# The inverse list of a mixture-of-experts stage in the order of the expert tiles, and ScalarE marking the places

### What is the reference?

```python
E, D, H, TOP_K = 8, 256, 512, 2
logits = jnp.einsum('bsd,de->bse', input, Wg)
probs = jax.nn.softmax(logits, axis=-1)
top_vals, top_idx = jax.lax.top_k(probs, TOP_K)
top_vals = top_vals / jnp.sum(top_vals, axis=-1, keepdims=True)
onehot = jax.nn.one_hot(top_idx, E, dtype=input.dtype)
mask = jnp.sum(onehot, axis=2)
scores = jnp.sum(onehot * top_vals[..., None], axis=2)
xm = input[None] * jnp.moveaxis(mask, -1, 0)[..., None]
h = jax.nn.relu(jnp.einsum('ebsd,edh->ebsh', xm, W1) + b1[:, None, None, :])
y = jnp.einsum('ebsh,ehd->ebsd', h, W2) + b2[:, None, None, :]
out = jnp.sum(y * jnp.moveaxis(scores, -1, 0)[..., None], axis=0)
...
x = _layernorm(x + out, axis=-1)
```

### What was edited?

The sum of products is turned round: the columns of places are now on the partitions (`high_hot` is now the left operand and `low_hot` the right). ScalarE copies the sum out of PSUM (`by_place`). VectorE compares the column number of each expert tile with the partition number (`wanted`), and one more product, `by_place` with `wanted`, gives a list of 39 columns in the order of the tiles. `from_row` and `to_row` hold these; the gather and the scatter of tile i read column i of them directly, and `pick`, `from_now`, `to_now` and the lookup in `down_bias` are gone. The squares of `low_hot` of the first two groups move from GpSimd to ScalarE, and the marks and sums go by five parts (`MARKED`) in place of three groups. The marks of `high_hot` leave `place` for a function `mark` of their own, called at later steps.

```diff
         low_i = carve(2 * NT).bitcast(mybir.dt.int32).rearrange("p (k t) -> p k t", k=2)
         upto_high = carve(P)
         low_hot, high_hot = (carve(2 * NT * P).rearrange("p (k t q) -> p k t q", k=2, q=P) for _ in range(2))
-        to_row, from_row = (carve(COLUMNS).bitcast(mybir.dt.uint32) for _ in range(2))
-        to_now, from_now = (carve(2).bitcast(mybir.dt.uint32) for _ in range(2))
+        to_row, from_row = (carve(SLOT_TILES).bitcast(mybir.dt.uint32) for _ in range(2))
+        by_place, wanted = carve(P), carve(SLOT_TILES)
         assert pos[0] <= YT_AT
 
...
@@ -314,6 +313,8 @@
         LAG = 3
 
         GROUPS = [(0, 5), (5, 10), (10, NT)]
+
+        MARKED = [(0, 0, 3), (0, 3, 5), (1, 5, 10), (2, 10, 13), (2, 13, NT)]
...
@@ -541,28 +543,23 @@
             nc.gpsimd.affine_select(out=earlier, in_=ones, compare_op=ALU.is_ge, fill=0.0, base=-1,
                                     pattern=[[1, P]], channel_multiplier=-1).then_inc(s_tri, 1)
 
-            for g, (t0, t1) in enumerate(GROUPS[:-1]):
-                pool.wait_ge(placed, g + 1)
-                shape = [P, 2, t1 - t0, P]
-                apart = low_hot[:, :, t0:t1]
-                link(nc.gpsimd.tensor_tensor(apart, upto.unsqueeze(1).unsqueeze(1).broadcast_to(shape),
-                                             low[:, :, t0:t1].unsqueeze(3).broadcast_to(shape), ALU.subtract))
-                nc.gpsimd.tensor_tensor(apart, apart, apart, ALU.mult).then_inc(squared, 1)
-
             def gather(i, s):
 
-                pool.wait_ge(from_picked, i + 1)
+                if i == 0:
+                    pool.wait_ge(rows_known, 1)
                 if i >= 2:
                     pool.wait_ge(xs_t, i - 1)
                 pool.indirect_dma_start(out=xs_in[:, s], out_offset=None, in_=x_norm[:, :],
-                                        in_offset=bass.IndirectOffsetOnAxis(ap=from_now[:, s:s + 1], axis=0)).then_inc(xs_loaded[s], 16)
+                                        in_offset=bass.IndirectOffsetOnAxis(ap=from_row[:, i:i + 1], axis=0)).then_inc(xs_loaded[s], 16)
 
             def store_results(i, s):
                 pool.wait_ge(y_biased, i + 1)
-                if i >= 1:
+                if i == 0:
+                    pool.wait_ge(rows_known, 2)
+                else:
 
                     pool.wait_ge(ys_stored[1 - s], (i + s) * 8)
-                pool.indirect_dma_start(out=y_token[:, :], out_offset=bass.IndirectOffsetOnAxis(ap=to_now[:, s:s + 1], axis=0),
+                pool.indirect_dma_start(out=y_token[:, :], out_offset=bass.IndirectOffsetOnAxis(ap=to_row[:, i:i + 1], axis=0),
                                         in_=y_out[:, s], in_offset=None).then_inc(ys_stored[s], 16)
 
             pool.wait_ge(x_stored, 16 * NT)
...
@@ -691,6 +688,17 @@
                 nc.scalar.activation(q2t[:, a, 512 * ch:512 * (ch + 1)], psum[:, 6 + a, :], ACT.Identity,
                                      bias=bias_col[:, 2, a:a + 1]).then_inc(q2_evac, 1)
 
+            def square_low(g, t):
+                if t == GROUPS[g][0]:
+                    act.wait_ge(placed, g + 1)
+                for k in range(2):
+                    nc.scalar.activation(low_hot[:, k, t], upto, ACT.Square, bias=low[:, k, t:t + 1], scale=-1.0
+                                         ).then_inc(squared, 1)
+
+            def relu_low(t0, t1):
+                act.wait_ge(squared, 2 * t1)
+                nc.scalar.activation(low_hot[:, :, t0:t1], low_hot[:, :, t0:t1], ACT.Relu, bias=1.0, scale=-1.0).then_inc(low_done, 1)
+
             def proj_copies(stage):
...
+                    if stage == 1 and NT <= t < NT + MARKED[0][2]:
+                        square_low(0, t - NT)
+                    elif stage == 1 and t == NT + MARKED[0][2]:
+                        relu_low(*MARKED[0][1:])
...
@@ -737,19 +749,12 @@
 
             proj_copies(1)
 
-            for g, (t0, t1) in enumerate(GROUPS):
-                apart = low_hot[:, :, t0:t1]
-                if g < len(GROUPS) - 1:
-                    act.wait_ge(squared, g + 1)
-                else:
-                    act.wait_ge(placed, g + 1)
-                    for k in range(2):
-                        for t in range(t0, t1):
-                            nc.scalar.activation(low_hot[:, k, t], upto, ACT.Square, bias=low[:, k, t:t + 1], scale=-1.0
-                                                 ).then_inc(squared, 1)
-                    act.wait_ge(squared, g + 2 * (t1 - t0))
-                nc.scalar.activation(apart, apart, ACT.Relu, bias=1.0, scale=-1.0).then_inc(low_done, 1)
-
+            for g, t0, t1 in MARKED[1:]:
+                for t in range(t0, t1):
+                    square_low(g, t)
+                relu_low(t0, t1)
+            act.wait_ge(rows_summed, 1)
+            nc.scalar.copy(by_place, psum[:, 1, 0:P]).then_inc(rows_kept, 1)
 
             act.wait_ge(lg_sub, 1)
...
@@ -991,13 +996,6 @@
                     cross_norm((j - LAG) // 8)
 
 
-            def pick(i, s):
-
-                at = dve.value_load(tile_place[0:1, bass.ds(i, 1)], min_val=0, max_val=COLUMNS - 1)
-                if not (isinstance(i, int) and i < 2):
-                    dve.wait_ge(xs_loaded[s], (i - s) * 8)
-                nc.vector.tensor_copy(from_now[:, s:s + 1], from_row[:, bass.ds(at, 1)]).then_inc(from_picked, 1)
-
             number_of = e_rows[:, 0].unsqueeze(1)
...
                 link(nc.vector.tensor_tensor(high[:, :, ts], rows[:, 5:7, ts], low[:, :, ts], ALU.subtract))
                 nc.vector.scalar_tensor_tensor(out=value[:, :, ts], in0=low[:, :, ts], scalar=-4.0, in1=result_row[:, :, ts],
                                                op0=ALU.mult, op1=ALU.add).then_inc(placed, 1)
+
+            def mark(g):
+
                 dve.wait_ge(placed, g + 1)
-                for t in range(t0, t1):
+                for t in range(*GROUPS[g]):
                     for k in range(2):
                         nc.vector.tensor_scalar(high_hot[:, k, t], upto_high, high[:, k, t:t + 1], value[:, k, t:t + 1],
                                                 ALU.is_equal, ALU.mult).then_inc(high_done, 1)
@@ -1057,6 +1058,12 @@
                         choose(g)
                     if t == rank_step(g):
                         place(g)
+                if t == rank_step(0) + 1:
+                    mark(0)
+                if t == GROUPS[-1][1] + 7:
+                    mark(1)
+                if t == rank_step(2):
+                    mark(2)
...
-            link(nc.vector.tensor_copy(tile_place[:, 0:SLOT_TILES], tile_row[:, 0:SLOT_TILES]))
+            nc.vector.tensor_scalar(wanted, tile_row[:, 0:SLOT_TILES], lane, None, ALU.is_equal).then_inc(tiles_wanted, 1)
             nc.vector.tensor_copy(tile_expert[:, 0:SLOT_TILES], tile_e[:, 0:SLOT_TILES]).then_inc(tiles_known, 1)
 
-            dve.wait_ge(rows_summed, 1)
-            nc.vector.tensor_scalar(from_row, psum[:, 1, 0:COLUMNS], spare_row, 0.25, ALU.add, ALU.mult).then_inc(rows_known, 1)
-            dve.wait_ge(rows_known, 1)
-            pick(0, 0)
-            pick(1, 1)
-            nc.vector.tensor_scalar(to_row, psum[:, 1, 0:COLUMNS], spare_row, None, ALU.add).then_inc(rows_known, 1)
+            dve.wait_ge(rows_there, 1)
+            nc.vector.tensor_scalar(from_row, psum[:, 2, 0:SLOT_TILES], spare_row, 0.25, ALU.add, ALU.mult).then_inc(rows_known, 1)
+            nc.vector.tensor_scalar(to_row, psum[:, 2, 0:SLOT_TILES], spare_row, None, ALU.add).then_inc(rows_known, 1)
             nc.vector.tensor_tensor(prob, logits, bc(best), ALU.subtract).then_inc(lg_sub, 1)
 
             def up_bias(i, s):
...
@@ -1120,8 +1124,6 @@
                 dve.wait_ge(down_ready, i + 1)
                 if not (isinstance(i, int) and i < 2):
                     dve.wait_ge(ys_stored[s], ys_turn(i, s))
-                at = dve.value_load(tile_place[0:1, bass.ds(i, 1)], min_val=0, max_val=COLUMNS - 1)
-                nc.vector.tensor_copy(to_now[:, s:s + 1], to_row[:, bass.ds(at, 1)])
                 nc.vector.tensor_tensor(y_out[:, s], psum[:, 4 + s, 0:C], b2_rows[:, bass.ds(e * C, C)], ALU.add).then_inc(y_biased, 1)
...
             take_w1(1, 1)
-            def expert_biases(i, s, take=True, ahead=True):
+            def expert_biases(i, s, take=True):
                 up_bias(i, s)
                 if take:
                     take_w1(i + 2, s)
-                if ahead:
-                    pick(i + 3, 1 - s)
                 down_bias(i - 1, 1 - s)
 
...
 
-            pick(2, 0)
-            pick(3, 1)
             up_bias(0, 0)
             take_w1(2, 0)
             expert_biases(1, 1)
             expert_biases(2, 0)
-            with dve.Fori(1, (SLOT_TILES - 5) // 2) as m:
+            with dve.Fori(1, (SLOT_TILES - 3) // 2) as m:
                 expert_biases(m * 2 + 1, 1)
                 expert_biases(m * 2 + 2, 0)
-            expert_biases(SLOT_TILES - 4, 1)
-            expert_biases(SLOT_TILES - 3, 0, ahead=False)
...
```

(50 more changed lines are left out.)

### Where does the old version spend its time?

The page is one execution under the profiler, slowest core; times in us unless marked ns, Lnnn a source line. Parts: engine busy times, 40 slices in busy tenths (PEclk is TensorE's granted clock), DMA queues, the critical chain, the costliest instruction groups (busy, mean ns, idle before and its releaser), DMA issues.

```text
span 842.5 us, 15966 instructions
## 1 busy us (share of the span) xinstructions
PE 717.2 (85%) x5387; PEld 420.9 (50%) x5388; DVE 590.6 (70%) x1045; ACT 476.4 (57%) x946; POOL 190.6 (23%) x244
## 2 busy tenths in 40 slices
PE   5788999999999999999998999895569888888900
PEld 4453333333333333334574555575568777777700
DVE  4795999999999999982475777468844444444436
ACT  5554888888888888886675555562311121212126
POOL 1041011100000000001034444203134434444333
PEclk9895999999999999997999999996679999999955
DMA  6787374404040000006100000180011111111162
GB/s 193 191 226 192 115 167 112 72 9 76 4 77 5 3 3 3 3 3 215 39 1 0 2 1 1 41 280 31 1 32 56 56 56 56 56 56 56 51 217 96
DMA packets 37343, 60.11 MB, mean 71 GB/s; under 512 B 7782, under 2 KB 21152, under 8 KB 37152
## 3 DMA queue, kind: packets, MB, share of 16 engines
q1 hardware_dynamic: 31632, 48.53, 21.0%
q0 software_dynamic: 3744, 10.23, 3.8%
q10 hardware_dynamic: 1904, 0.53, 0.3%
HBM read 36.99 MB, written 22.15 MB: 70 GB/s over the span
## 4 chain that ended last, share of the span: by engine, by line
PE 56%; DVEq 13%; DVE 10%; issue 8%; ACT 7%; DMA 5%; POOL 1%; ACTq 1%; SPq 0%; POOLq 0%
PE psum L1327 17%; PE psum L1314 13%; PE psum L1276 6%; PE psum L1542 4%; PE psum L1464 3%; PE psum L1426 3%; DVEq L1123 2%; DVEq L996 2%; DVEq L1103 2%; DVEq L1113 2%; DVEq L1119 2%; PE psum L1553 2%; ACT xt L664 2%; PE psum L1490 1%; DVE stat L855 1%
## 5 line engine op out<-in xcount | busy, mean ns | idle before, releaser
L855 DVE TENSOR_REDUCE stat<-psum 128x2 f32<-128x1024 f32 x256 | 310.7, 1223 | 22.5 <-PE psum L1276 20.4
L664 ACT ACTIVATE xt<-psum 128x512 f32<-128x512 f32 x512 | 277.8, 597 | 69.7 <-PE psum L1314 53.7
L1327 PE MATMUL psum<-xt,big 128*32 128x256 f32 x2048 | 169.2, 404 | 4.1 <-ACT o_sb L655 4.0
L1314 PE MATMUL psum<-stacks 50*128 50x512 f32 x512 | 132.7, 514 | 5.1 <-DMA stacks<-shift_rows 3.1
L1276 PE MATMUL psum<-stacks 48*128 48x512 f32 x512 | 107.4, 415 | 6.8 <-DMA stacks<-qk_parts 5.7
L1314 PEld LDWEIGHTS psum<-stacks 50*128 50x128 f32 x512 | 49.6, 189 | 110.9 <-ACT xt L664 94.5
L767 ACT ACTIVATE xt<-xt 128x512 f32<-128x512 f32 x39 | 24.6, 630 | 130.8 <-DVE xt L1107 129.6
L1616 PE MATMUL psum<-big,xt 128*128 x312 | 77.1, 390 | 22.1 <-ACT xt L767 21.9
L1327 PEld LDWEIGHTS psum<-xt,big 128*32 128x32 f32 x2048 | 41.5, 109 | 98.9 <-ACT xt L664 85.9
L1606 PEld LDWEIGHTS psum<-xt,v_ring 128*128 128x128 f32 x624 | 77.3, 195 | 3.6 <-issue 1.7
L1606 PE MATMUL psum<-xt,v_ring 128*128 128x128 f32 x624 | 77.8, 279 | 1.1 <-ACT xt L761 0.6
(11 more groups left out here) (194 smaller groups left out, 890.9 us busy)
## 6 DMA issues: line engine op xcount, KB each, us to landing
stacks<-qk_parts SPq DMA_DIRECT2D x28, 384.0 KB, 8.3
big<-in_L_ffn_W SPq DMA_DIRECT2D x16, 512.0 KB, 8.3
qk_parts<-late_stage SPq DMA_DIRECT2D x6, 512.0 KB, 6.6
big<-y_token SPq DMA_DIRECT2D x3, 1024.0 KB, 11.8
x_sb<-in_x SPq DMA_DIRECT2D x4, 512.0 KB, 8.1
qk_parts<-first_stage SPq DMA_DIRECT2D x8, 256.0 KB, 7.8
qk_parts<-first_stage SPq DMA_DIRECT2D x4, 512.0 KB, 12.5
x_norm<-x_sb SPq DMA_DIRECT2D x16, 128.0 KB, 3.6
```

What stands on the lines that cost most here:

```text
L664: nc.scalar.activation(probs[:, kt % 2 * G + h, :], psum[:, st_bank(u, i), :], ACT.Exp, scale=SCALE).then_inc(exp_done, 1)
L855: nc.vector.reduce_max(out_, psum[:, 2 * (k % 2):2 * (k % 2) + 2, :], AX).then_inc(sm_free, 1)
L1314: mm = pe.matmul(psum[:, st_bank(u, i + s), :], stacks[rows_, n % SLOTS, 1, p, kt * P:(kt + 1) * P], stacks[rows_, n % SLOTS, 0, p, q * HA ...
L1327: mm = pe.matmul(psum[32 * h:32 * h + 32, O_BANK, cols], v_res[:, b * TB + kt, at:at + 32], probs[:, kt % 2 * G + h, cols], start=(kt == 0 ...
```

### How fast was the old version?

| what | us |
|---|---|
| measured, median of 3 | 843.95 |
| the profiled execution, its own time | 844.33 |
| its span in the trace | 842.5 |
| TensorE busy | 717.2 (85%) |
| VectorE busy | 590.6 (70%) |
| ScalarE busy | 476.4 (57%) |
| GpSimd busy | 190.6 (23%) |
| L557, gather by indirect DMA, x39 | 38.9 |
| L565, scatter by indirect DMA, x39 | 38.6 |
| L1107, up bias on VectorE, x39 | 27.0 |

### Faster or slower?

New time over old: 0.9429, so faster.

| what | before | after |
|---|---|---|
| measured, median of 4 runs each, us | 841.17 (836.88 to 846.35) | 798.67 (790.68 to 807.28) |
| ratio, 95% interval | | 0.9429 (0.9345 to 0.9512) |
| the profiled execution, its own time, us | 844.33 | 807.28 |
| its span, us | 842.5 | 805.5 |

What follows compares the result with a forecast made beforehand. VectorE's queue was taken to bound the expert loop, with TensorE the limit after the change. Loop -30 us and routing -4 us gave 844 - 30 - 4 = 810 us, taken as 811, range 800 to 826.

Steps and rivals of the forecast that it cites:

- the two lookups: Expert loop, VectorE's queue: register load plus one-column copy each, put at 1.17 us (list) and 0.6 us (down bias) a tile.
- VectorE's need without them: Expert loop: VectorE needs about 4.8 - 1.8 = 3.0 us a tile without the lookups, so TensorE takes over as limit.
- TensorE's pace: Expert loop: TensorE sets 3.95 us a tile against 4.8, over about 35 tiles: -30 us.
- The step that failed: Router: the squares that move to ScalarE fall into idle time; no gain was counted.
- The routing's end: Before the first gather: VectorE's tile arithmetic becomes the limit, gather starts near 611.5 instead of 615.31: -4 us.
- The way to the other side: Loop and router: TensorE's load and relu wait hold 4.8 us, squares delay router's copies; about 848 us, no separate chance.

### Why was the prediction wrong in its size?

The direction and the main mechanism held, but the measured 798.67 us lies under the range of 800 to 826. The forecast took 34 us off, from a loop over the expert tiles shorter by 30 us and a routing shorter by 4; the traces show 47: 33.6 from the loop, 10.0 from the router, 3.2 from the routing behind it and 0.3 at the end. The router's 10.0 us were not in the forecast: without them the traces would give 841.17 - 37.1 = 804 us, inside the range.

- **Main cause: VectorE's queue in the expert loop.** The kernel looked up two columns per expert tile, each with a register load and a one-column copy on VectorE, and VectorE's queue, not any engine's work, set 4.75 us a tile. With both lookups gone a tile takes 3.73 us, and the stretch from first gather to last scatter went from 188.7 to 155.0 us. Putting both back in the changed kernel gave 188.3 us; two loads whose values nobody used gave 180.2 us. So 25.2 of the 33.6 us are the loads' time in the queue, about 0.6 us each, and most of the rest goes with the two copies, 0.14 us each; it is not that the gather hung on them. The Trainium skill, "DMA: Bandwidth & Descriptors", section "Latency and other measured facts", gives a floor of about 600 ns for a `tensor_load`; these runs agree, with 4.75 - 4.00 = 0.75 us for one load and one copy of 0.15 us. The forecast put the two lookups at 1.17 and 0.6 us and VectorE's need without them at 3.0 us; the one lookup measured by itself cost 0.75 us, and the need is 3.25 us (an estimate). This didn't move the sum, as TensorE is the limit either way.
- **The term that was sized wrong in the loop: TensorE's pace.** I took 3.95 us a tile as the new bound, between 3.7 us (a stretch in which TensorE was busy throughout with 70 products) and 4.1 us (its busy time per tile in the stalled steady state). It was 3.73 us. The busy time of the stalled state is not what the work needs: in the changed kernel's timeline the three groups of a tile's products are recorded with 1.95, 0.38 and 1.89 us, 4.22 together, and go by in 3.73, since packed ones overlap and ones that wait for each other don't. The first number alone was the right one; it would have given (4.75 - 3.73) x 35 = 36 us. 33.6 were measured, since in the kernel before the first two and the last four distances from tile to tile were shorter than 4.75 us already (2.87 and 3.93; 4.43, 3.98, 3.60 and 2.47).
- **The step that failed: the router was given no gain at all.** The forecast said only that the squares moved from GpSimd to ScalarE fall into idle time. Nothing in the traces speaks against that, but taking them off GpSimd freed VectorE. In the kernel before, VectorE's ten marks of a group (one for each tile and choice, `high_hot`) took 6.9 us where they take 2.65 us without GpSimd, twice. The stretch from the first choice of experts to the last placement went from 40.2 to 30.2 us. With only those squares moved to ScalarE in the kernel before it took 32.3 us, so 7.9 of the 10.0 us are this; with only the marks moved to later steps and GpSimd unchanged it took 36.7 us. The other 2.1 us go with the rest of the rearrangement, of which the later marks are a part; no run separates them further. The 6.9 us stand in the timeline of the kernel before, and the forecast took nothing from them.
- **The routing's end, foreseen at 4 us, gave 3.2.** The limit was the one named, VectorE's arithmetic on the expert tiles, which ended at 610.41 us in the trace before and at 610.54 in the one after. The extra product, the eviction of its result and the start of the gather took 1.7 us behind it where I had allowed for 1.1; I had left out the 0.86 us between the list and the gather's start. The first lookups account for part of the 3.2: with both of them back in the changed kernel the stretch from last placement to first gather was 11.5 us against 10.2.
- **The way to the other side didn't happen.** It had TensorE's own register load and the wait for the relu hold the loop at 4.8 us, and the squares on ScalarE delay the router by more than 4 us. TensorE has its load still, and ran at 20.00 of 20 us busy; its wait for the relu was the echo of VectorE being late. The router's stage got shorter, not longer.

Why TensorE is now the limit is shown too: with one more register load taken out of VectorE's loop (each tile then used expert 0's first weights) a tile still took 3.73 us. With one of the two lookups left in, it took 4.00 us and the loop 161.3 us, so half the change would already have brought 27 of the loop's 33.6 us.

### What carries over to other kernels?

Where the chain of waits names an engine's queue rather than the engine, count its register loads: this loop was bound by the queue of an engine that was busy for 9.01 of 20 us. Order data once, before the loop, so that the loop's addresses are fixed or follow its counter. For the new bound take a stretch in which the next engine was fully busy, not its busy time while it was being held up. And look for single instructions of VectorE far above their median beside GpSimd: they show what moving work off GpSimd will free.

### What did the runs show of the hardware that was not expected?

- An operation of VectorE that meets one of GpSimd's can stand until that one ends. A mark of 338 ns in the median took 2478 ns beside a GpSimd operation of 2.33 us, and with the marks moved away a `TENSOR_TENSOR` of 0.21 us took 2.36 us and ended within 0.1 us of GpSimd's; a copy out of PSUM and a reduction beside the same GpSimd operation took their usual 0.21 and 0.20 us. The Trainium skill, "SBUF — State Buffer", section "Who interferes with whom", says that VectorE and GpSimd share a pair of ports, held as an exclusive lock for a whole instruction by whichever comes first; that a VectorE instruction with two inputs in SBUF contends for it with a GpSimd instruction that reads SBUF; and that a `tensor_scalar` does when it runs in a two-port mode. The trace agrees for the instructions with two inputs, and single instructions stopped rather than all of them slowing. The marks are `tensor_scalar` and were held; which mode they ran in no trace shows.
- A register load of VectorE costs its queue 0.6 us, whether or not its value is used: a tile took 4.47 us with five loads and no small copies, 4.75 with five loads and both copies, 4.00 with four loads and one copy. The loads run on under VectorE's operations: the three large operations of a tile (0.69, 0.69 and 0.42 us) and five loads of 0.6 us would add up to 4.80 us, and the tile took 4.47.
